# The delta rule's inverse, w, u and scan as 32x32 products on the diagonal of TensorE's array

**Profiler page.** How to read it: one execution, slowest core, us unless ns; L and a number is a source line. 1 busy time by engine, 2 the same in 40 slices (tenths; PEclk the granted TensorE clock), 3 DMA queues, 4 the chain that set the end, 5 groups by cost and what they waited for, 6 DMA issues and landing times.

```text
span 866.9 us, 10625 instructions; the slowest of 8 cores (857.9 to 866.9 us)
## 1 busy us (share of the span) xinstructions
PE 764.2 (88%) x4171; PEld 390.7 (45%) x4171; DVE 431.7 (50%) x857; ACT 329.9 (38%) x500; POOL 103.0 (12%) x127
## 2 busy tenths in 40 slices
PE   5668897999989899979997979998999897789998
PEld 2546453444443456535443335754444355533443
DVE  3682333688245376349762635534433358634332
ACT  3556311446630345424664216435022355431121
POOL 2157430100000100000000001002000223100000
PEclk9585666999979799999999989989999989789999
DMA  2008900000000000000000020000000000000000
GB/s 59 3 3 231 294 1 1 0 1 1 1 0 1 0 1 2 1 1 1 1 1 0 1 82 16 1 2 0 0 1 0 1 0 2 1 1 0 0 1 12
DMA packets 9974, 15.65 MB, mean 18 GB/s; under 512 B 3970, under 2 KB 6788, under 8 KB 9412
## 3 DMA queue, kind: packets, MB, share of 16 engines
q1 hardware_dynamic: 9924, 14.97, 6.0%
HBM read 14.70 MB, written 0.26 MB: 17 GB/s over the span
## 4 chain that ended last, share of the span: by engine, by line
PE 70%; DVE 15%; ACT 6%; issue 6%; POOL 1%; POOLq 0%; DMA 0%; ACTq 0%; DVEq 0%; SPq 0%; PEldq 0%
PE banks L661 65%; DVE work L1622 5%; ACT L2081 3%; ACT work L2081 2%; ACT delta L2081 1%; PE banks L696 1%; PE banks L805 1%; POOL kept L2485 1%; DVE hT L1500 1%; ACT sq L2081 1%; PE banks L765 1%; PE banks L811 1%; PE banks L681 0%; POOLq L623 0%; DMA ident<-in_ident 0%
## 5 line engine op out<-in xcount | busy, mean ns | idle before, releaser
L2081 ACT ACTIVATE work<-banks 128x512 f32<-128x512 f32 (+8 forms) x261 | 172.7, 681 | 278.9 <-PE banks L661 272.0
L661 PE MATMUL banks<-work,weights 128*128 128x512 f32 (+1 forms) x432 | 211.3, 617 | 7.5 <-DVE work L1832 2.3
L661 PEld LDWEIGHTS banks<-work,weights 128*128 128x128 f32 (+1 forms) x432 | 81.0, 197 | 105.3 <-issue 88.4
L1622 DVE TENSOR_REDUCE work<-banks 128x1 f32<-128x512 f32 (+3 forms) x192 | 113.2, 620 | 28.7 <-PE banks L661 27.5
L661 PE MATMUL banks<-km,qs 128*128 128x512 f32 (+5 forms) x224 | 94.4, 447 | 7.9 <-DVE work L1622 2.7
L1890 DVE TENSOR_TENSOR work<-work,banks 128x512 f32<-128x512 f32 x64 | 44.0, 687 | 100.6 <-ACT work L2081 76.9
L661 PE MATMUL banks<-hT,weights 128*128 128x512 f32 x156 | 79.3, 615 | 3.4 <-ACT work L2081 2.4
L661 PE MATMUL banks<-delta 32*32 32x32 f32 (+7 forms) x1072 | 60.8, 272 | 20.1 <-ACT delta L2081 8.0
L661 PE MATMUL banks<-qa,km 128*128 128x512 f32 (+5 forms) x256 | 71.1, 370 | 0.6 <-DVE qa L1708 0.2
L661 PE MATMUL banks<-zeros_b 128*128 128x512 bf16 (+2 forms) x273 | 71.5, 355 | 0.0
L661 PEld LDWEIGHTS banks<-km,qs 128*128 128x128 f32 x224 | 41.3, 189 | 52.0 <-DVE work L1622 34.6
(11 more groups left out here) (278 smaller groups left out, 794.9 us busy)
## 6 DMA issues: line engine op xcount, KB each, us to landing
weights<-in_mo_gate SPq DMA_DIRECT2D x1, 2048.0 KB
weights<-in_mo_up SPq DMA_DIRECT2D x1, 2048.0 KB
weights<-in_mo_down SPq DMA_DIRECT2D x1, 2048.0 KB, 7.7
weights<-in_ff_w SPq DMA_DIRECT2D x1, 1024.0 KB
delta<-in_band_qk SPq DMA_DIRECT2D x1, 320.0 KB
delta<-in_band_kq SPq DMA_DIRECT2D x1, 320.0 KB
xT<-in_x SPq DMA_DIRECT2D x1, 256.0 KB, 2.7
weights<-in_win_weight SPq DMA_DIRECT2D x1, 256.0 KB
```

The lines of the kernel that those rows point to most:

```text
L661: return pe.matmul(o, lhsT, rhs, start=start, stop=stop, skip_group_check=True)
L1622: dve.tensor_reduce(mx[:, g % 2, n:n + 1], s1[:, i % 2, 0:e - a], AX.X, ALU.max)\
L2081: return act.activation(o, i, fn, **k)
```

**Old kernel.**

- time, median of 3 runs: 868.85 us (868.35 to 871.65)
- the profiled execution: 868.72 us, span 866.9 us on its slowest core, core 4
- spans of the 8 cores: 857.9 to 866.9 us, granted clock 0.907 to 0.918
- busy in the span: TensorE 88%, VectorE 50%, ScalarE 38%, GpSimd 12%
- chain that ended last: TensorE 70%, VectorE 15%, ScalarE 6%, issue 6%
- first grams of `solve` start: 33.51 us
- last output copies end, next part's first product: 95.58 us, 96.41 us

**Computes.**

```python
T = jnp.where(tri, 0.0, -(kb @ jnp.swapaxes(k, -1, -2)))
for i in range(1, chunk):                              # chunk = 32
    T = T.at[..., i, :].add(jnp.einsum('...j,...jl->...l', T[..., i, :], T))
T = T + jnp.eye(chunk, dtype=T.dtype)
u = T @ v
w = T @ kb
def step(S, xs):
    qi, ki, ui, wi = xs
    attn = jnp.where(fmask, 0.0, qi @ jnp.swapaxes(ki, -1, -2))
    u2 = ui - wi @ S
    oi = qi @ S + attn @ u2
    return (S + jnp.swapaxes(ki, -1, -2) @ u2, oi)
...
fs = _fir(vh, fir_short)                               # 3 taps
fl = _fir(vh, fir_long)                                # 31 taps
```

**Modification.** Every product of the levels, of w and u and of the scan's two links takes 32x32 operands, each on its own 32 rows and 32 columns of the array, and no operand is spread over a block diagonal. X is transposed by VectorE, 32x32 tile by tile. All heads' scores, and later all their outputs, share one bank. The taps and their products are placed anew between the levels, and the scan has no `stay_warm`. Where the printed kernel has the removed lines, the diff leaves them out.

```diff
-TURN, PAIR, UPDATE, STATE_TERM, HEADS = 0, 1, 7, 6, 2
-TURNED_GRAM = (0, 1, 6, 7)
+GRAM, TURNED_GRAM, VALUES_BANKS, KEYS_BANKS = (2, 3, 4, 5), (0, 1, 6, 7), (0, 1, 2, 3), (4, 5, 6, 7)
+UPDATE, PAIR, SCORES, SPARE, KEYS_TOKENS, VALUES_TOKENS = 0, 1, 2, 5, 6, 7
+STATE, OUTPUTS, STATE_TERM = 0, 2, 6
...
-        XT = A.take(NT, CHUNKS, CHUNK)
-        spread_X = A.take(NT, DH, CHUNKS, CHUNK)
-        spread_Y = A.take(NT, CHUNKS, DH, CHUNK // 2)
-        turned_X = spread_Y.rearrange("p t c h k -> p (t c h k)")[:, 0:L]
-        spread_w = A.take(NC, DH, CHUNK)
-        spread_k = A.take(NC, DH, DK)
+        Y = A.take(NT, DH, CHUNK // 2)
+        XT = A.take(NT, DH, CHUNK)
+        w_T = A.take(L)
+        keys_turned = A.take(NC, DK)
...
 # TensorE, solve
...
-                            m = mm(banks[r, HEADS + n, tok], k_T[r, tok], q_T[r, tok])
+                            m = mm(banks[r, SCORES, tok], k_T[r, tok], q_T[r, tok])
...
+                def level(n):
+                    half = CHUNK // 2
+                    pe.wait_ge(*due("xa_ready", n))
+                    pe.wait_ge(*due("joined", n))
+                    for a in range(NC):
+                        for c in range(CHUNKS):
+                            r = rows_of(c)
+                            m = mm(banks[r, PAIR, a * half:(a + 1) * half], gram_joins[r, n - 1, a * CHUNK:(a + 1) * CHUNK],
+                                   upper(tiles_X[r, a:a + 1, :], n))
+                    m.then_inc(sig["y_ready"], 1)
+                    fill(1, banks[:, SPARE, :])
+                    pe.wait_ge(*due("yb_ready", n))
+                    pe.wait_ge(*due("xt_done", n))
+                    for a in range(NC):
+                        for c in range(CHUNKS):
+                            r = rows_of(c)
+                            m = mm(banks[r, UPDATE, a * half:(a + 1) * half], tiles_XT[r, a, :], tiles_Y[r, a, :])
+                    m.then_inc(sig["z_ready"], 1)
+                    fill(1, banks[:, SPARE, :])
...
-                turn_X()
+                level(1)
                 pe.wait_ge(*due("qk_done", 4))
-                for src, bank in ((kb_T, STATE_TERM), (vb_T, UPDATE)):
+                for src, bank in ((kb_T, KEYS_TOKENS), (vb_T, VALUES_TOKENS)):
...
+                level(2)
                 own_scores()
-                for n in range(1, LEVELS + 1):
...
-                for src, bank in ((vb_tok, UPDATE), (kb_tok, PAIR)):
-                    for t in range(NT):
-                        for x in range(DH):
-                            m = mm(banks[rows_of(x), bank, t * P:(t + 1) * P], src[:, t, rows_of(x)],
-                                   spread_X[:, t, x, :, :].rearrange("p c k -> p (c k)"))
-                    m.then_inc(sig["wu_ready"], 1)
+                level(3)
+                level(4)
+                pe.wait_ge(*due("xt_done", LEVELS + 1))
+                pe.wait_ge(*due("tok_done", 2))
+                pe.wait_ge(*due("at_done", 1))
+                for t in range(NT):
+                    for n in range(DH):
                         for c in range(CHUNKS):
+                            r = rows_of(c)
+                            m = mm(banks[rows_of(n), VALUES_BANKS[c], t * CHUNK:(t + 1) * CHUNK], XT[r, t, n, :], vb_tok[r, t, rows_of(n)])
+                m.then_inc(sig["wu_ready"], 1)
+                for t in range(NT):
+                    for n in range(DH):
+                        for c in range(CHUNKS):
+                            r = rows_of(c)
+                            m = mm(banks[rows_of(n), KEYS_BANKS[c], t * CHUNK:(t + 1) * CHUNK], kb_tok[r, t, rows_of(n)], XT[r, t, n, :])
+                m.then_inc(sig["wu_ready"], 1)
...
                         at = (c % 2) * DK
-                        mm(banks[:, STATE_TERM, at:at + DK], spread_w[:, c, :, :].rearrange("p h k -> p (h k)"), states[:, c, :])\
-                            .then_inc(sig["ws_ready"], 1)
-                        stay_warm(banks[:, PAIR, :], STEP_WARM)
+                        for n in range(DH):
+                            r = rows_of(n)
+                            m = mm(banks[r, STATE_TERM, at:at + DK], w_T[r, c * CHUNK:(c + 1) * CHUNK], states[r, c, :])
+                        m.then_inc(sig["ws_ready"], 1)
                         pe.wait_ge(*due("u2_ready", c))
                     if c < NC - 1:
-                        mm(banks[:, TURN, 0:DK], spread_k[:, c, :, :].rearrange("p h k -> p (h k)"), u2[:, c, :], start=(c == 0),
-                           stop=False).then_inc(sig["su_ready"], 1)
+                        for n in range(DH):
+                            r = rows_of(n)
+                            m = mm(banks[r, STATE, 0:DK], keys_turned[r, c, :], u2[r, c, :], start=(c == 0), stop=False)
+                        m.then_inc(sig["su_ready"], 1)
...
-                    elif 1 <= c < NC - 1:
-                        stay_warm(banks[:, PAIR, :], STEP_WARM)
...
 # VectorE, solve
...
                 own_tap(1)
+                own_tap(2)
+
+                def turn_X():
+                    dve.transpose(XT.rearrange("p t h k -> p (t h k)"), X.rearrange("p t h k -> p (t h k)")).then_inc(sig["xt_done"], 1)
+
                 dve.wait_ge(*due("gram_done", 2))
                 join(dve, 0).then_inc(sig["joined"], 1)
-                dve.wait_ge(blocks_zero, 4)
-                for c in range(2):
-                    dve.tensor_copy(blocks_X[rows_of(c), :, c, :], tiles_X[rows_of(c), :, :]).then_inc(sig["xb_ready"], 1)
-                own_tap(2)
...
+                turn_X()
                 for n in range(1, LEVELS + 1):
                     dve.wait_ge(*due("y_ready", n))
...
+                    dve.tensor_copy(Y.rearrange("p t h k -> p (t h k)"), banks[:, PAIR, 0:L // 2]).then_inc(sig["yb_ready"], 1)
+                    if n == 1:
+                        dve.transpose(keys_turned.rearrange("p c k -> p (c k)"), k_T).then_inc(sig["keys_turned"], 1)
+                    own_tap(n + 2)
                     dve.wait_ge(*due("z_ready", n))
...
+                    dve.tensor_tensor(upper(tiles_X, n), upper(tiles_X, n), packed(banks[:, UPDATE, 0:L // 2], n), ALU.add)\
+                        .then_inc(sig["xa_ready"], 1)
+                    dve.wait_ge(*due("xa_ready", n + 1))
+                    turn_X()
...
                 dve.wait_ge(*due("wu_ready", 1))
-                dve.transpose(u2.rearrange("p c k -> p (c k)"), banks[:, UPDATE, :]).then_inc(sig["ub_ready"], 1)
-                dve.wait_ge(*due("wu_ready", 2))
...
+                dve.tensor_copy(u2.rearrange("p (t c) k -> p t c k", t=NT),
+                                banks[:, VALUES_BANKS[0]:VALUES_BANKS[0] + CHUNKS, 0:P].rearrange("p c (t k) -> p t c k", t=NT))\
+                    .then_inc(sig["ub_ready"], 1)
...
                 dve.wait_ge(*due("o_ready", 1))
-                for n in range(2):
-                    r = rows_of(n)
-                    dve.tensor_copy(f3[r, 2, :], banks[r, HEADS + n, :]).then_inc(sig["o_done"], 1)
+                dve.tensor_copy(f3[:, 2, :], banks[:, OUTPUTS, :]).then_inc(sig["o_done"], 1)
...
 # ScalarE, solve
...
-                f(kb_tok, tiles(STATE_TERM), ACT.Copy).then_inc(sig["tok_done"], 1)
-                f(vb_tok, tiles(UPDATE), ACT.Copy).then_inc(sig["tok_done"], 1)
-                for n in range(1, LEVELS + 1):
...
+                f(kb_tok, tiles(KEYS_TOKENS), ACT.Copy).then_inc(sig["tok_done"], 1)
+                f(vb_tok, tiles(VALUES_TOKENS), ACT.Copy).then_inc(sig["tok_done"], 1)
+                later_products(AHEAD, AHEAD + 2)
+                act.wait_ge(*due("at_ready", 1))
+                f(within.rearrange("p c k -> p (c k)"), banks[:, SCORES, :], ACT.Copy).then_inc(sig["at_done"], 1)
+                later_products(AHEAD + 2, AHEAD + 6)
                 act.wait_ge(*due("wu_ready", 2))
...
+                f(w_T.rearrange("p (t c k) -> p t c k", t=NT, c=CHUNKS),
+                  banks[:, KEYS_BANKS[0]:KEYS_BANKS[0] + CHUNKS, 0:P].rearrange("p c (t k) -> p t c k", t=NT), ACT.Copy)\
+                    .then_inc(sig["wb_ready"], 1)
+                later_products(AHEAD + 6, len(LATER_TAPS))
...
 # GpSimd
...
-            for zero in (spread_X, spread_Y, spread_w, spread_k):
-                pool.memset(zero, 0.0).then_inc(blocks_zero, 1)
```

More of the change, by code:

```diff
@@ L227 @@
         deviation_ready=1, inverse_step=3, inverse_ready=1, rsx_ready=1, rstd_ready=1, qk_done=4, gram_ready=2, gram_done=2,
-        tok_ready=2, tok_done=2, x_step=1, xa_ready=6, xb_ready=20, xt_ready=4, xt_done=4, joined=4, y_ready=4, yb_ready=16, z_ready=4,
-        at_ready=1, at_done=4, at_masked=1, kb_done=4, wu_ready=2, wb_ready=4, ub_ready=1,
-        su_ready=15, S_ready=15, ws_ready=15, u2_ready=15, o_ready=1, o_done=4,
+        tok_ready=2, tok_done=2, x_step=1, xa_ready=5, xt_done=5, joined=4, y_ready=4, yb_ready=4, z_ready=4,
+        at_ready=1, at_done=1, at_masked=1, keys_turned=1, wu_ready=2, wb_ready=1, ub_ready=1,
```

(133 more changed lines are left out.)

1 line of the change is left out of this document (removed).

**After the run.** Change in run time: +1.2%.

The changed kernel takes 880.06 us (median of 4 runs, 879.19 to 888.14) where the kernel before took 868.6 us (median of 4, 867.12 to 871.65). The ratio of the two is 1.0116, 95% interval 1.0084 to 1.0147: slower by 1.2%, or by some 10 to 11.5 us. The execution of 888.14 us, in which the cores of one die show a lower granted clock, is left out of the ratio. The forecast was 860.5 us, so it missed in direction as well as in size.

A forecast was written before the change was run, and what follows sets the result against it. The prediction took `solve` to be bound by a chain of latencies, with products far from filling TensorE. It summed 868.85 + 0.5 - 2.4 - 7 - 0.5 + 1 = 860.5 us, range 856.5 to 866.

The forecast's parts named there:

- A phase of 128 records takes at most 1.7 us, I estimate 1.3: Inverse, each level's two product phases: 64 small products each, priced at 12 ns a record from 160 gram records in 1.86 us.
- The inverse at +0.5 us: Inverse levels: a new level takes 3.6 to 4.5 us against 3.9; range 0 to +1 us, said +0.5.
- w and u at -2.4 us: w and u: 128 small products take about 3.4 us, with only one VectorE transpose and one copy around them; 2.4 us back.
- The scan, 0.25 us for each of 29 links: Scan: a link's four small products take about 0.4 us on TensorE against 0.63; some 29 links save 7 us.
- The end at -0.5 us: End of the outputs: ScalarE's two copies go, saving 0.5 us.
- The missing warm products: Scan without stay_warm: costs little, since the clock is at half there already; no term in the sum.
- A later rise of the clock in the mixing part, +1 us: Mixing part, behind the scan: the clock rises later, which gives back 1 us.
- The strongest way to the slower side: Inverse, scan, into mixing: sparser TensorE holds half clock, small products cost latency singly, scan gains nothing; about 873 us; slower 0.07.

**Why the prediction was wrong.**

The main cause: TensorE's instructions arrive in blocks of 256, 3.6 to 3.9 us apart in the changed kernel's inverse, where no large load runs, and the changed kernel asks for them faster. Each fp32 product is four instructions (two weight loads, two matmuls), so one of the two product phases of a level, 64 products or 128 matmul records, is one block. The inverse, from the first gram to the last level's addition, went from 25.5 to 40.2 us, and TensorE's idle time without any semaphore in it from 2.1 to 11.9 us. With half as many products of twice the columns in the levels, half the left operands left out, the whole kernel was 14.3 us faster than the changed one and the inverse took 24.9 us. The Trainium skill, "Runtime: NRT & Kernel Launch", section "Instruction fetch mechanics", has the block: 16 KiB, 256 instructions. The packets here agree (0.54 MB in 33, 0.69 MB in 42). It also calls the cost of crossing a border mostly hidden; here it was not, with gaps of 1.2 to 2.0 us at each border between two blocks from 60 to 72 us.

Step by step:

- "A phase of 128 records takes at most 1.7 us, I estimate 1.3": this is the step that failed. The execution alone was near the upper figure, with blocks of about 115 records in 1.7 to 1.8 us, and not at 1.3. But the price came from the front of a burst, 160 records in 1.86 us, and left out what stood behind it. In the kernel before, the rest of that burst starts only at 37.20 us, after 1.82 us of idle time with the releaser "issue":

```profile
37.20 1.21 PE L661 MATMUL banks<-delta 32*32 32x32 f32 x96 [1.82 <-issue]
```

In the last levels a phase costs 3.9 us, and a level 7.8, not 3.6 to 4.5.
- The inverse at +0.5 us: it was +14.6. The copies saved on VectorE and ScalarE were real, but they were no longer what a phase waits for. From 60 to 76 us the chain of work that ended last goes through products and "issue", but for 1.15 us of VectorE behind the last level.
- w and u at -2.4 us: +0.9, up to the scan's first subtraction. The 256 records of their 128 small products are two blocks, and the borders stand 3.7 and 3.4 us apart (75.96, 79.69, 83.13), where the forecast had 3.4 us for both.
- The scan, 0.25 us for each of 29 links (a product and the small VectorE operation behind it), 7 us: right. A link's product went from 0.65 to 0.37 us in the chain, a step from 1.85 to 1.28, the stretch from 25.8 to 18.0 us. A late step has 64 instructions in 1.28 us, so 256 in 5.1 us, and no gap stands between the steps. With only the scan changed, the kernel is faster than before: ratio 0.9935, about 5.6 us.
- The end at -0.5 us: +1.9. The last outputs are 96 records in a row, a gap of 2.28 us stands before 94 of them, and the saved copies don't make up for it. It is again a border: the block's packet starts only at 101.8 us, beside loads of 298 GB/s.
- The missing warm products "cost little": borne out, as far as the intervals reach (5 us). With the wide bf16 product behind w S put back in each step of the scan, the ratio was 1.0116, the same as without.
- A later rise of the clock in the mixing part, +1 us: the clock was no lower there, 0.76 against 0.74 on the slowest cores. The part was 2.1 us longer for another reason, seen in the trace only. The weights' loads begin when w is there, at about 81 us and no longer at 65, so GpSimd's work on them came late and fell on VectorE's chain. The chain's three small operations, before and after, and GpSimd's memset in the same time:

```profile
122.45 0.59 DVE L2029 TENSOR_SCALAR delta<-delta 128x16 f32<-128x16 f32 x3
```

```profile
132.65 3.20 DVE L2011 TENSOR_SCALAR delta<-delta 128x16 f32<-128x16 f32 x3
...
132.43 1.80 POOL L2518 MEMSET kept<- 128x2048 f32 x1
```

The Trainium skill, "SBUF — State Buffer", section "SBUF: two separate sides", has VectorE and GpSimd share a pair of ports, which only some of VectorE's instructions need and which one engine holds for its whole instruction. The trace agrees with that: the three took 2.6 us more. No run varied it alone, so this is read and not shown.

- "The strongest way to the slower side" named the half clock, small products that cost latency one by one, and a scan without gain, 873 us. The half clock came (0.61 from 44 to 60 us and 0.50 from 60 to 75, against 1.00 before), but it was not the main cost: with half the instructions the inverse was as short as in the kernel before, at a clock of 0.63. Neither of the other two came.

What stays open: how much the half clock in the levels adds. A run with three wide bf16 products where there was one behind each phase was to tell, and the clock stayed at 0.50 to 0.53 in the last levels. Open too is why the mixing part with only the scan changed took 46.8 us on the slowest core against 43.4 us before, and what the 3.9 us of a block are made of beyond the 1.35 us that its packet takes.

**What to carry to other kernels.**

Before cutting a product into many small ones, count TensorE's instructions (an fp32 product is four) and divide by the time: here 256 came in 3.3 to 4.1 us, 13 to 16 ns each, and in 4.5 to 8.4 us while large loads ran. A stretch of latencies, such as the scan, gains from small products; a stretch of bursts, such as the inverse with 64 products a phase, loses. And when a rate is read from a burst, read the start of the next row as well: an idle time with the releaser "issue" is part of the price.

**What the runs showed of the hardware.**

- The supply of TensorE's instructions has a rhythm of its own: borders every 128 fp32 records, 3.9 us apart in the last levels of the changed kernel and 3.3 to 4.1 us in the runs of the experiments. The packet that brings a block takes 0.9 to 1.5 us of that, and it starts about 1 us behind a border.
- It is slowed by large loads in the same core: with 32 small products added per scan step the borders came 4.5 to 8.4 us apart beside loads of 196 to 278 GB/s, and 3.45 to 4.0 us apart with the loads held back. The scan took 45.6 and 25.8 us. The packets were no longer beside the loads (0.9 to 1.4 us in both), but started 1.7 to 6.0 us behind a border where it was 1.0 to 1.1 us.
- Time in which TensorE asks for little does not lay up blocks. From 24 to 33.5 us of the changed kernel it ran 27 matmul records, and no packet came. The grams behind it still stood for 1.86 us after 160 records, with no load running.
- Four 32x32 products, each on its own rows and columns, take 0.37 us in the chain of waits, where one 128x128 product with the same 32 columns took 0.65 us, both at half clock.
